# Four places for halves of 0/1 matrices, and one column of each attention turn fetched by SyncE row by row

### What is the reference?

```python
def gat_layer(x, src, dst, Ws, Wd, a_s, a_d, b):
    xs = (x @ Ws).reshape(n, H, C)          # n = 12500, H = 2, C = 32
    xd = (x @ Wd).reshape(n, H, C)
    al_s = jnp.einsum('nhc,hc->nh', xs, a_s)
    al_d = jnp.einsum('nhc,hc->nh', xd, a_d)
    e = jax.nn.leaky_relu(al_s[src] + al_d[dst], negative_slope=0.2)
    m = jax.ops.segment_max(e, dst, num_segments=n)
    ex = jnp.exp(e - m[dst])
    den = jax.ops.segment_sum(ex, dst, num_segments=n)
    msg = xs[src] * (ex / den[dst])[:, :, None]
    return jax.ops.segment_sum(msg, dst, num_segments=n).reshape(n, H * C) + b
```

### What was edited?

The matrix halves get four places (`ein`, `z`, `z2`, `keep_z`) in rotation in place of two, each with its own two semaphores; the waits of TensorE and VectorE on them are counted anew. One column of slot 4 is taken from POOL, which then fetches 110 columns in a turn. SyncE fetches that column: before each of 16 of the turn's 28 loads it reads 8 node ids from `row_ids` in device memory into registers and issues 8 transfers of one row (272 bytes) each. Before the first it waits until VectorE is done with slot 4 of the turn before; before the 23rd load it waits until all 128 rows have landed and tells VectorE. `row_ids` is laid out once, early in the convolution.

```diff
+ROW_SLOT, ROW_COL, RG = 4, 0, 8
+HOLDERS = 4
+ROUNDS = NPE * 2 // HOLDERS
...
-        hot_in = [t[:, :].bitcast(f8)[:, 0:HB].rearrange("p (i e) -> p i e", e=P) for t in (ein, z)]
+        holders = [t[:, 0:HB // 4] for t in (ein, z, z2, keep_z[:, :, :].rearrange("p c j -> p (c j)").bitcast(f32))]
+        hot_in = [t.bitcast(f8).rearrange("p (i e) -> p i e", e=P) for t in holders]
...
+                sp.dma_start(row_ids.rearrange("i p -> p i"),
+                             src.rearrange("(p i b j) -> b j p i", i=ITER, b=SLOTS, j=J)[ROW_SLOT, ROW_COL]).then_inc(row_ids_turned, 16)
...
+                def fetch_rows(it, first):
+
+                    _, nodes = nc.values_load_multi_w_load_instructions(
+                        row_ids[bass.ds(it, 1), first:first + RG], engines=(mybir.EngineType.SP,),
+                        min_val=0, max_val=N - 1, skip_runtime_bounds_check_because="ids of nodes lie in 0..N-1")
+                    for i, node in enumerate(nodes):
+                        sp.dma_start(slot_rows[first + i:first + i + 1, ROW_SLOT, ROW_COL, :],
+                                     table[bass.ds(node, 1), :]).then_inc(rows_landed, 16)
+
                 def turn(it, last):
                     for n, (way, m) in enumerate(SOURCE):
                         for h in range(2):
-                            held(hot_free[h], (L * ITER + it) * NPE + n + 1)
+                            if n == 11 and h == 0:
+                                sp.wait_ge(rows_landed, 16 * P)
+                                sp.sem_clear(rows_landed)
+                                sp.sem_inc(rows_here, 1)
+                            if n == 3 and h == 0:
+                                held(slot_ready, (L + 1) * CHUNKS + it * SLOTS + ROW_SLOT + 1)
+                            if 3 <= n < 11:
+                                fetch_rows(it, (2 * n + h - 6) * RG)
+                            k, uses = (2 * n + h) % HOLDERS, (L * ITER + it) * ROUNDS + (2 * n + h) // HOLDERS
+                            held(hot_free[k], uses + 1)
...
-                            sp.dma_start((ein, z)[h][:, 0:HB // 4], column).then_inc(hot_loaded[h], 16)
+                            sp.dma_start(holders[k], column).then_inc(hot_loaded[k], 16)
...
-                    for j in range(J - by_pe[b]):
+                    for j in range(by_pe[b] > 0 and b == ROW_SLOT, J - by_pe[b]):
...
-                        dve.wait_ge(gat_gathered[b], (ONE_STEP - 16 * BY_PE[b]) * (L * ITER + it + 1))
+                        dve.wait_ge(gat_gathered[b], (ONE_STEP - 16 * (BY_PE[b] + (b == ROW_SLOT))) * (L * ITER + it + 1))
+                        if b == ROW_SLOT:
+                            dve.sem_inc(dve_turn, 1)
+                            dve.wait_ge(rows_here, L * ITER + it + 1)
```

More of the change, by code:

```diff
@@ L88, in build @@
         msgs = dram("msgs", (CHUNKS, P, C * J))
+        row_ids = dram("row_ids", (ITER, P), i32)
         hot_ids = dram("hot_ids", (ITER * NC, P), i32)
@@ L263, in build @@
         hot_stored = [sem(f"hot_stored{h}") for h in range(2)]
-        hot_loaded = [sem(f"hot_loaded{h}") for h in range(2)]
-        hot_free = [sem(f"hot_free{h}") for h in range(2)]
+        hot_loaded = [sem(f"hot_loaded{k}") for k in range(HOLDERS)]
+        hot_free = [sem(f"hot_free{k}") for k in range(HOLDERS)]
         pe_taken = sem("pe_taken")
+        row_ids_turned, rows_landed, rows_here = sem("row_ids_turned"), sem("rows_landed"), sem("rows_here")
         blanked, marks_ready, marked, ring_used = sem("blanked"), sem("marks_ready"), sem("marked"), sem("ring_used")
@@ L363, in _ @@
                 sp.sem_inc(hot_stored[h], 16)
-                sp.sem_inc(hot_free[h], 1)
+                for k in range(h, HOLDERS, 2):
+                    sp.sem_inc(hot_free[k], 1)
                 sp.sem_inc(split_free[h], 1)
@@ L541, in _ @@
             sp.wait_ge(marked, 16 * NM * ITER)
+            sp.wait_ge(row_ids_turned, 16)
             with sp.Fori(0, LAYERS) as L:
@@ L947, in pick_columns @@
                     for h in range(2):
-                        pe.wait_ge(hot_loaded[h], 16 * (g + 1))
+                        k, uses = (2 * n + h) % HOLDERS, (L * ITER + it) * ROUNDS + (2 * n + h) // HOLDERS
+                        pe.wait_ge(hot_loaded[k], 16 * (uses + 1))
                         pe.sem_inc(pe_turn, 1)
                         for i in range(HALF):
-                            last = nc.tensor.matmul(picked[n % 3].rearrange("p t r -> p (t r)"), hot_in[h][:, i, :],
+                            last = nc.tensor.matmul(picked[n % 3].rearrange("p t r -> p (t r)"), hot_in[k][:, i, :],
                                                     T3[:, h * HALF + i, :], start=(h + i == 0), stop=(h == 1 and i == HALF - 1))
-                        last.then_inc(hot_free[h], 1)
+                        last.then_inc(hot_free[k], 1)
             with pe.Fori(0, LAYERS) as L:
@@ L1369, in gat_pass @@
                         for n in [n for n, (slot, _) in enumerate(PE_COLS) if slot == b]:
-                            dve.wait_ge(hot_free[1], (L * ITER + it) * NPE + n + 2)
+                            dve.wait_ge(hot_free[(2 * n + 1) % HOLDERS], (L * ITER + it) * ROUNDS + (2 * n + 1) // HOLDERS + 2)
                             dve.sem_inc(dve_turn, 1)
```

### What does the profiler show before the change?

How to read it: one execution, slowest core, us unless ns; L and a number is a source line. 1 busy time by engine, 2 the same in 40 slices (tenths; PEclk the granted TensorE clock), 3 DMA queues, 4 the chain that set the end, 5 groups by cost and what they waited for, 6 DMA issues and landing times. The chain is left out here.

```text
span 17157.7 us, 279787 instructions
## 1 busy us (share of the span) xinstructions
PE 9899.7 (58%) x105124; PEld 9377.5 (55%) x105124; DVE 8419.5 (49%) x10877; ACT 3635.8 (21%) x3618; POOL 12507.9 (73%) x12808
## 2 busy tenths in 40 slices
PE   1000000000032788888885788888885688888885
PEld 1000000000011788888884788888885688888885
DVE  2698787887885333333332333333332333333334
ACT  0111111111384212111211111111111111111111
POOL 5777777777787777777775777777775777777775
PEclk9999999999999999999996899999997899999997
DMA  9566565665683666666663666666663566666664
GB/s 306 189 234 221 205 225 204 215 215 208 239 301 119 206 216 218 221 215 216 222 216 102 193 220 218 214 215 212 219 220 121 174 218 220 216 217 218 215 221 139
DMA packets 1000711, 3595.56 MB, mean 210 GB/s; under 512 B 290224, under 2 KB 316017, under 8 KB 999073
## 3 DMA queue, kind: packets, MB, share of 16 engines
q1 hardware_dynamic: 544272, 2829.58, 46.5%
q0 software_dynamic: 401440, 423.38, 11.4%
q10 hardware_dynamic: 54000, 326.42, 4.7%
HBM read 2349.40 MB, written 1229.02 MB: 209 GB/s over the span
## 5 line engine op out<-in xcount | busy, mean ns | idle before, releaser
L562 POOL DMA_INDIRECT rows<-table,ring_ids x11450 | 10813.6, 944 | 3688.6 <-issue 3443.4
L951 PE MATMUL banks<-T,ein 128*128 128x198 bf16 x51450 | 4799.6, 253 | 855.8 <-issue 322.9
L951 PEld LDWEIGHTS banks<-T,ein 128*128 128x128 fp8e4 x51450 | 4582.4, 99 | 997.6 <-issue 963.7
L951 PE MATMUL banks<-T,z 128*128 128x198 bf16 x51450 | 4704.5, 250 | 648.2 <-DMA z<-hot_m 407.2
L951 PEld LDWEIGHTS banks<-T,z 128*128 128x128 fp8e4 x51450 | 4487.3, 98 | 827.9 <-issue 814.1
L1373 DVE COPY sq<-banks 128x66 f32<-128x66 f32 x1050 | 237.0, 226 | 5544.0 <-PE banks L951 5465.6
L919 PE MATMUL banks<-stat,ones 128*128 128x128 f32 x2 | 0.8, 500 | 4437.7 <-DVEq L1185 4437.7
L919 PEld LDWEIGHTS banks<-stat,ones 128*128 128x128 f32 x2 | 0.5, 309 | 4438.0 <-DVEq L1185 4438.0
L1148 DVE TENSOR_TENSOR T<-banks,query 128x6272 fp8e4<-128x6272 f32 x300 | 1993.2, 6686 | 41.8 <-issue 41.8
L842 ACT ACTIVATE banks<-exps 128x825 f32<-128x825 f32 x750 | 618.4, 857 | 6022.1 <-DVE exps L1398 6022.1
L1401 DVE TENSOR_TENSOR X<-rows,banks 128x1600 f32<-128x1600 f32 x375 | 1139.0, 3037 | 756.0 <-ACT X L845 756.0
(11 more groups left out here) (258 smaller groups left out, 6103.5 us busy)
## 6 DMA issues: line engine op xcount, KB each, us to landing
ein<-hot_m SPq DMA_DIRECT2D x600, 784.0 KB
z<-hot_m SPq DMA_DIRECT2D x600, 784.0 KB
ein<-hot SPq DMA_DIRECT2D x450, 784.0 KB
z<-hot SPq DMA_DIRECT2D x450, 784.0 KB
sums<-stage_rows ACTq DMA_DIRECT2D x375, 850.0 KB
hot_m<-T SPq DMA_DIRECT2D x200, 1568.0 KB
hot<-T SPq DMA_DIRECT2D x300, 784.0 KB, 3.4
rows<-table,ring_ids POOLq DMA_INDIRECT x11450, 2.9
```

Of the source, the lines that this page charges most:

```text
L562: return pool.indirect_dma_start(out=out_, out_offset=None, in_=table_, in_offset=at(col))
L951: last = nc.tensor.matmul(picked[n % 3].rearrange("p t r -> p (t r)"), hot_in[h][:, i, :], T3[:, h * HALF + i, :], start=(h + i == 0), sto ...
```

### How long did it take before?

| what | value |
|---|---|
| median of three runs | 17242.24 us |
| profiled execution, its own time | 17159.49 us |
| its span in the trace | 17157.7 us |
| POOL busy | 12507.9 us (73%) |
| PE busy, weight loads beside it | 9899.7 us (58%) |
| VectorE busy | 8419.5 us (49%) |
| mean granted TensorE clock | 0.96 |
| two halves loaded by SyncE without a wait, issue to issue (9502.45 to 9503.05 us) | 0.60 us |

### What happened to the run time?

The edit cost 13.3% of the run time.

The changed kernel takes 19526.42 us (median of four runs, 19523.72 to 19533.2) against 17234.58 us before: a ratio of 1.1327, 95% interval 1.1301 to 1.1354. It is slower by 13%; faster by 1.7% was forecast. Nearly all of it lies behind the convolution: the first half was loaded at 5616 us before the change and at 5624 us after it.

A forecast was written before the change was run, and what follows sets the result against it. POOL's 110 gathers were to set the attention turn at 137.3 us, SyncE's 132 us fitting inside. About 4 us saved of 141.6, 75 times, is 300 us: 17242 becomes about 16950 us, between 16820 and 18200.

The forecast's parts named there:

- TensorE and POOL were even: Attention turns: TensorE starts a half every 5.24 us, 0.82 of it waiting for a load; POOL's 111 columns need 138.5 us.
- four places would leave POOL to set the turn: Attention turns: TensorE's 28 halves fall to about 120 us plus pauses, so POOL's 110 gathers set 137.3 us.
- 4 us a turn for the places and the column together: Attention turns: about 4 us saved of 141.6, 75 times, or 300 us.
- one column less is one gather a turn: POOL's attention turn: 110 gathers instead of 111 columns, one gather every 1.25 us.
- a turn is bounded by 16 groups plus 46 us: SyncE's cycle from slot 4 left to left again: 132 us at 5.4 us a group; above 5.7 SyncE sets the turn.
- eight issues cost 2.6 to 4.8 us and the load 0.6: SyncE's group: eight issues of 0.33 us, with address arithmetic up to 0.60 each, plus a 0.6 us load.
- the 1.4 us of the smallest transfer: SyncE's group: assumed price for reading ids, giving a group of 4.6 to 6.8 us, likeliest 5.4.
- the dearest case: SyncE's group at 6.8 us, by dearer issues or slower reading: turn 155 us, time about 18250 us.
- the prediction's own sum: SyncE's turn: 16 groups plus 46 us for last rows and load (9), six halves (25) and VectorE's slot (12).
- the way to the slower side: SyncE sets the turn through dearer issues or slower id reading: about 18250 us at 6.8 us a group; slower given 0.38.

### Why was the prediction wrong?

The main cause: SyncE needs 7.8 us for a group, which is eight ids read, their eight rows issued and the next half loaded; 4.1 us of them go to the reading of the ids. A turn's 16 groups and the 48 us behind them follow one another without overlap, so the turn is 174.8 us where POOL would need 137.3. POOL waits the difference out: over the whole kernel 2650 us for VectorE's ids and 372 us at the ends of the three layers. In the whole change without the reading, its row addresses fixed, these waits were 7 and 62 us, and the kernel took 16632 us; with the reading it took 19526. That is 2894 us more as measured, or 2785 us by the ratios, as the kernel before took 17142 us beside the one and 17235 us beside the other.

Point by point:

- That TensorE and POOL were even, TensorE a little behind because each half was loaded only when its place came free, and that four places would leave POOL to set the turn: right. With the four places alone POOL's turn fell from 141.6 to 138.6 us and the kernel took 16723 us, 419 us less. The size was short. The prediction summed 4 us a turn for the places and the column together, 300 us. It left out the end of each layer, where POOL had waited 108 to 110 us for the last sums and with four places waited 21: 264 us in the three layers. Its waits for ids in the turns fell by 199 us, 30 of which came back as ordinary pauses; that makes 433 of the 436 us between the two profiled executions.
- That one column less is one gather a turn: right. The kernel without the reading was 91 us below the four places alone; 75 gathers at 1.25 us are 94 us.
- That a turn is bounded by 16 groups plus 46 us, since the groups start when VectorE has left slot 4: right. In a turn of the changed kernel the 16 groups took 127.2 us and what is behind them 48.5. With 16 ids a read, so a double group of 14.07 us before each of eight loads, the rule gives 161 us and the trace 164.4.
- That eight issues cost 2.6 to 4.8 us and the load 0.6: right, 3.1 us and 0.6.
- "The reading of ids has no row, and I take the 1.4 us of the smallest transfer": this is the step that failed. The landing of that transfer was no measure of a register read. The line became two reads, of a pointer (2.51 us) and then of eight ids (1.07 us), and with the operations around them 4.1 us pass. So the group was 7.8 us and not 5.4, over the 6.8 us that had been taken as the dearest case, for about 18250 us. With 7.8 us the prediction's own sum gives a turn of 170.8 us and about 19430 us, where 19526 was measured: the term was mis-sized, and the way to the slower side, a slower reading that lets SyncE set the turn, was the one that it had named.

By the trace the program line that reads at an address from the turn's number is two reads, and the dearer is the one that stands first, right behind a load. With the ids of one turn read in all turns, and so no pointer, the kernel took 18123 us, with turns of 155.8 us; the read of the ids then stood first and took 2.53 us in place of 1.07.

The Trainium skill, "Runtime: NRT & Kernel Launch", section "Instruction fetch mechanics", puts a load of registers from device memory at about 200 ns for each register. An estimate from it is 1.6 us for eight ids; the trace has 1.07 us for eight and 1.90 us for sixteen, 0.1 us for each more, and the measurement decides. At that rate the 2.51 us of the pointer's read would be some twelve registers; the eight ids in the same place took 2.53 us.

What the reading costs is not its own 4.1 us times 16. When all ids were read but only one row of each eight was fetched, the group was 5.1 us and the kernel took 16632 us, as without any read. By an estimate from these figures SyncE hides behind POOL under a group of about 5.6 us (137 less 48, divided by 16), and above that each us in a group is 16 us in the turn and 1200 us in the time; no run stood nearer to that edge than 5.1 and 6.4 us. The forecast had the group 0.2 us under it, on a price that no row supported.

### What carries over to other kernels?

Moving a little work to an idle queue is paid at that queue's price, and the loads queued behind it wait as long as it takes; before anything else, find a measured price for each new kind of instruction, and where there is none, let the range and the chances show how near the edge the sum stands. A cycle of waits (here slot 4 left, groups, halves, slot 4 left) has to be summed as a whole; by an estimate, 16 groups of 7.8 us and 12 loads of 0.6 us are 132 us, so SyncE's work alone would have fitted into POOL's 137 us if it could have started earlier, which was not tried. Of a change with two parts, time each alone: here the four places alone gave 2.4% that the rows then buried.

### What did the runs show of the hardware that was not expected?

The first register read right behind SyncE's loads is slow, whatever it reads: a pointer behind one load 2.51 us, the ids themselves behind one load 2.53 us (when no pointer was read), a pointer behind two loads 3.96 us; the eight ids right behind another read take 1.07 us. The number of row issues in the group before does not matter: with one row in place of eight the pointer's read was 2.53 us.

The distance to the load does. In that kernel, with one row of each eight fetched, SyncE had to wait for slot 4 before the first read of most turns. In 58 of the 72 turns in which a pointer is read, that first read came more than 5 us after the last load, and took 1.0 to 1.2 us; in the other 14 it came 0.3 us after the load and took 2.2 to 3.0 us. One of the 58, with the load before it:

```profile
12051.40 0.33 SPq L559 DMA_DIRECT2D z<-hot_m  x1
L534 SPq TENSOR_LOAD <-row_ids_ptr x1: 1041/1041/1041, 12058.5 to 12058.5; - x1
```

So some 1.5 us of the first read's 2.5 come with the load just ahead of it, and are not the price of a pointer. What the read waits for there was not tried and stays open: of the reads right behind a load in that kernel, 45 of 1094 were under 1.5 us as well. Nor was it tried to read the ids somewhere else than right behind a load.
